# Full-width products issued as two halves of 64 output channels in a Winograd convolution

### Which function is being tuned?

```python
def _gn(v, G=32, eps=1e-5):
    g = v.reshape(B_, G, C_ // G, H_, W_)
    m = jnp.mean(g, axis=(2, 3, 4), keepdims=True)
    s = jnp.var(g, axis=(2, 3, 4), keepdims=True)
    return ((g - m) / jnp.sqrt(s + eps)).reshape(v.shape)

patches = jnp.stack([xp[:, :, i:i + Ho, j:j + Wo] for i in range(K) for j in range(K)], axis=2)
out = jnp.einsum('bkl,ok->bol', patches.reshape(Bn, C * K * K, Ho * Wo), weight) + bias[None, :, None]
x = x + out.reshape(Bn, COUT, Ho, Wo)       # conv of _gn(x)
```

### What was edited?

Units A and B take each term as two products of 128 rows by 64 output channels, on the same input columns: output channels 0 to 63 go to partitions 0 to 63 of the bank, 64 to 127 to the other half. Unit R is as before. The number of matmuls and weight loads of A and B doubles; the arithmetic stays.

```diff
             def stage_of_products(stage, t, j):
 
                 n, kp = TILES[j], j % 2
-                images = (t,) if t != R else (0, 1)
-                couts = slice(0, P) if t != R else slice(P, CH)
+                sides = (0, 1)
...
-                        terms += [(ua[:, 0, s, kx, couts], parts, 0, kx),
-                                  (ua[:, 1, s, kx, couts], parts, 0, kx),
-                                  (ua[:, 0, s, kx, couts], parts, 1, kx)]
-                    terms += [(ur[:, s, kx, couts], stacks, 0, kx) for kx in range(KX)]
-                    terms += [(ul[:, s, couts], stacks, 0, KX - 1), (us[:, s, couts], stacks, 1, 0)]
-                    for i_term, (lhs, tile_of, which, kx) in enumerate(terms):
-                        for i in images:
-                            at = slice(0, P) if t != R else slice(i * REST, (i + 1) * REST)
-                            mm = nc.tensor.matmul(ps[at, CHAINS * t + chain, 0:n * W], lhs, tile_of(i, which, kx),
+                        terms += [(ua[:, 0, s, kx], parts, 0, kx), (ua[:, 1, s, kx], parts, 0, kx),
+                                  (ua[:, 0, s, kx], parts, 1, kx)]
+                    terms += [(ur[:, s, kx], stacks, 0, kx) for kx in range(KX)]
+                    terms += [(ul[:, s], stacks, 0, KX - 1), (us[:, s], stacks, 1, 0)]
+                    for i_term, (weights, tile_of, which, kx) in enumerate(terms):
+                        for side in sides:
+                            at = slice(side * REST, (side + 1) * REST)
+                            couts, i = (at, t) if t != R else (slice(P, CH), side)
+                            mm = nc.tensor.matmul(ps[at, CHAINS * t + chain, 0:n * W], weights[:, couts],
+                                                  tile_of(i, which, kx),
                                                   start=(stage == 0 and i_term == 0),
                                                   stop=(i_term == len(terms) - 1), skip_group_check=stage > 0)
                 mm.then_inc(products, 1)
```

### What does the profiler show before the change?

The page is one execution under the profiler, slowest core; times in us unless marked ns, Lnnn a source line. Parts: engine busy times, 40 slices in busy tenths (PEclk is TensorE's granted clock), DMA queues, the critical chain, the costliest instruction groups (busy, mean ns, idle before and its releaser), DMA issues.

```text
span 1573.7 us, 49900 instructions
## 1 busy us (share of the span) xinstructions
PE 1486.1 (94%) x21764; PEld 1402.7 (89%) x21764; DVE 1359.0 (86%) x2796; ACT 909.0 (58%) x1370; POOL 0.2 (0%) x4
## 2 busy tenths in 40 slices
PE   0399999999999999999999999999999999999998
PEld 0299999899998989999998999999989999999997
DVE  5688989989897988989988798988979988898995
ACT  5375574746647466574845648475574846647342
POOL 0000000000000000000000000000000000000000
PEclk9999999999999999999999999999999999999999
DMA  7184655647366373655637266374645738365432
GB/s 221 37 223 101 194 137 148 190 111 224 95 194 168 89 233 95 196 140 145 197 108 223 81 206 170 94 229 117 188 127 165 192 93 249 78 202 152 125 98 94
DMA packets 78218, 241.05 MB, mean 153 GB/s; under 512 B 13744, under 2 KB 13872, under 8 KB 71856
## 3 DMA queue, kind: packets, MB, share of 16 engines
q1 hardware_dynamic: 78000, 237.87, 53.7%
HBM read 80.94 MB, written 77.07 MB: 100 GB/s over the span
## 4 chain that ended last, share of the span: by engine, by line
PE 50%; DVE 20%; DMA 17%; SPq 5%; ACT 4%; issue 3%; DVEq 0%; ACTq 0%
PE ps L352 48%; DMA out<-xt 9%; DMA xt<-x 8%; DVE va L628 3%; DVE xt L662 3%; DVE diff L589 2%; ACT unread L398 2%; PE ps L324 2%; DVE vr L628 2%; DVE v L615 2%; DVE rest L636 1%; DVE v L618 1%; DVE part L651 1%; ACT va L467 1%; DVE part L652 1%
## 5 line engine op out<-in xcount | busy, mean ns | idle before, releaser
L352 PE MATMUL ps<-va,ua 128*128 128x224 f16 (+3 forms) x13824 | 1100.0, 250 | 24.5 <-DVE va L628 22.1
L352 PEld LDWEIGHTS ps<-va,ua 128*128 128x128 f16 (+1 forms) x13824 | 887.4, 103 | 94.9 <-issue 57.0
L479 ACT ACTIVATE prod<-ps,unscale 128x448 f32<-128x448 f32 (+1 forms) x576 | 331.8, 584 | 504.6 <-PE ps L352 503.3
L352 PE MATMUL ps<-st,ur 128*128 128x224 f16 (+3 forms) x4608 | 489.5, 249 | 0.0
L628 DVE SCALAR_TENSOR_TENSOR va<-v,rstd,va 128x1008 f16<-128x1008 f32 (+1 forms) x128 | 184.7, 1443 | 165.1 <-ACT va L467 165.0
L352 PEld LDWEIGHTS ps<-st,ur 128*128 128x128 f16 (+1 forms) x4608 | 314.3, 103 | 2.8
L352 PE MATMUL ps<-st,ul 128*128 128x224 f16 (+3 forms) x1536 | 286.6, 248 | 1.1 <-issue 1.1
L352 PE MATMUL ps<-st,us 128*128 128x224 f16 (+3 forms) x1536 | 287.1, 248 | 0.0
L662 DVE SCALAR_TENSOR_TENSOR xt<-part,biases,xt 128x896 f32<-128x896 f32 (+1 forms) x192 | 197.2, 1027 | 0.1
L467 ACT ACTIVATE va<-v,rstd 128x1008 f16<-128x1008 f32 (+1 forms) x128 | 162.9, 1273 | 45.1 <-DVE v L620 45.1
L589 DVE TENSOR_TENSOR diff<-xt 128x896 f32<-128x896 f32 (+1 forms) x192 | 185.7, 967 | 0.7 <-DVE ul L738 0.7
(11 more groups left out here) (66 smaller groups left out, 564.4 us busy)
## 6 DMA issues: line engine op xcount, KB each, us to landing
xt<-x SPq DMA_DIRECT2D x32, 1568.0 KB, 8.5
st<-vr SPq DMA_DIRECT2D x192, 174.0 KB, 4.0
out<-xt SPq DMA_DIRECT2D x64, 448.0 KB, 5.8
xt<-x SPq DMA_DIRECT2D x32, 784.0 KB, 9.4
st<-vr SPq DMA_DIRECT2D x192, 130.5 KB, 2.4
out<-xt SPq DMA_DIRECT2D x64, 336.0 KB, 3.2
out<-xt SPq DMA_DIRECT2D x64, 224.0 KB, 3.4
st<-vr SPq DMA_DIRECT2D x64, 173.9 KB, 4.3
```

The costliest lines, as they stand in the source:

```text
L352: mm = nc.tensor.matmul(ps[at, CHAINS * t + chain, 0:n * W], lhs, tile_of(i, which, kx), start=(stage == 0 and i_term == 0), stop=(i_term ...
L479: nc.scalar.mul(prod[:, t, stage, :, 0:n], ps[:, CHAINS * t:CHAINS * (t + 1), 0:n], unscale[:, c:c + 1])\
```

### How long did it take before?

| what | value |
|---|---|
| median of three runs | 1578.83 us (1578.4 to 1590.32) |
| profiled execution, its own time | 1575.52 us |
| its span in the trace | 1573.7 us |
| granted TensorE clock over the span | 0.992 |
| TensorE matmul busy (PE) | 1486.1 us, 94% |
| TensorE weight load busy (PEld) | 1402.7 us, 89% |
| VectorE busy | 1359.0 us, 86% |
| ScalarE busy | 909.0 us, 58% |
| ScalarE idle before the sums over new images (L398), ended by the DMA of x | 58.3 us |
| instruction fetches (queues q8 and q14) | 2.79 MB and 0.39 MB |

### What was expected?

The prediction took TensorE to bound the loop: 1578.8 us less 42 us for vanished changes of form, plus 3 us for less room for new images, gives 1540 us, between 1528 and 1562 us.

### Faster or slower?

Run time went up by 1.7%.

The changed kernel takes 1609.45 us (median of four runs, 1605.13 to 1618.49) against 1583.34 us for the kernel before on the same chips: ratio 1.0169, 95% interval 1.0102 to 1.0236. It is slower, by 1.7%; 1540 us was forecast.

The account below looks back on a forecast made before the run.

Parts of the forecast that it names:

- TensorE bounds the loop, and a shorter chain shortens the end almost one for one.: Whole loop: TensorE's products fill nearly the whole span; shorter chains of 14 products shorten the end almost one for one.
- VectorE, 1359 us busy, has room: VectorE beside the faster TensorE: its 1359 us of busy time were to fit in a loop of 1460 us.
- An undisturbed pair of halves costs as much as a whole product, and the changes of form cost 0.22 us for each stage, 42 us in all.: Chains of all units: work stays as long, two form changes per stage vanish; 192 x 0.22 us = 42 us saved.
- A faster TensorE leaves less room for the new images: 3 us.: ScalarE already idles 58.3 us for newly loaded images; less room for this takes 3 us off the gain.
- The strongest way to end slower is the supply of instructions: a pair of 168 columns at 84 instead of 74 ns, 1617 us.: TensorE's queue, 56 instructions for every chain: slower pairs would add 81 us, about 1617 us; slower overall had chance 0.06.
- the short run of the rest unit: Rest unit's half products before the change: their pace may have lived on an instruction queue filled earlier.
- The range and the chances: Whole kernel: 1528 to 1562 us; chances 0.87 faster by over 1%, 0.07 within 1%, 0.06 slower.

### Why was the prediction wrong?

**The main cause.** Halves need one and a half times the instructions, and a faster TensorE needs the next images sooner. Both reach the core over the same DMA engines, which in the changed kernel are busy for 0.73 of the second of the four steps of a pair of images (step 1) and at 0.9 or more for 6 to 9 us at a time in it. Either one, instructions or images, holds TensorE there for about as long, and its clock falls afterwards. The changed kernel stops 22 times for instructions, 46.9 us in all, against 3.5 us before; with whole products in step 1 alone these stops were 1.1 us, and TensorE waited 55.6 us for the new images' means instead. The table has the kernels with all DMA work as it is, with ScalarE's sums reading weights in place of the new images (so that they wait for no load, with all DMA work kept), and with loads of one image row instead of 56 (one execution each); the kernel before took 1583 to 1590 us as the median beside the different runs.

| time in us | DMA work as it is | sums wait for no image | loads of one row |
|---|---|---|---|
| whole products | 1583 | 1550 | 1545 |
| halves | 1609 | 1601 | 1511 |
| halves, whole products in step 1 alone | 1615 | not run | not run |

Late instructions alone (the middle column) leave the halves 1601 - 1550 = 51 us behind. Late images alone (the last row, with 1.1 us of stops for instructions) give 1615 us. With the loads cut to one row neither is late, and the halves are 34 us faster. The middle column and the row of whole products in step 1 each take one of the two away, and neither brings the time of the halves under that of the kernel before, 1583 us. That both removed together would do it with the DMA work kept is not shown, as the short loads also empty the DMA engines.

**"TensorE bounds the loop, and a shorter chain shortens the end almost one for one." Wrong.** This is the step that failed: TensorE alone was taken to set the loop, while a second loop, from one load of images to the next, ran beside it at nearly the same pace. It was read from busy shares (94%) and from 24.5 us of idle time, which is the idle time before the largest group of products alone; what TensorE waited for the new images' means stands at the averages:

```profile
PE ps L324 <- ACT split_mean L408: 15.1, 10, 3.1
```

The chain of waits on the page before said otherwise too:

```profile
PE 50%; DVE 20%; DMA 17%; SPq 5%; ACT 4%; issue 3%; DVEq 0%; ACTq 0%
```

Half of the chain that set the end ran outside TensorE. With whole products and sums that wait for no image the same view says 95%, and TensorE does bound that loop; the change paid only with the loads out of the way. The loop that binds beside TensorE can be followed in the two traces, by distances within a pair of images (mean over the 14 pairs that load images; A is the unit of the first 128 channels of one image, R that of the last 64 of both):

| us | before | after |
|---|---|---|
| start of step 2 to the issue of the next load of A | 61.5 | 61.9 |
| to the issue of the load of R | 12.4 | 12.9 |
| to ScalarE's sum over R (images arrived) | 10.5 | 11.0 |
| to the last part of the means on ScalarE | 3.3 | 3.3 |
| to the start of the next step 2 | 6.2 | 8.2 |
| one pair | 93.9 | 97.2 |

The first line spans steps 2, 3 and most of step 0. TensorE gained 0.46, 0.65 and 0.69 us in these, and the load came no sooner: VectorE's last long wait, 4.2 to 4.4 us for ScalarE (which itself had waited for TensorE's products), ends 19.9 us into step 2 in both kernels, and then VectorE has in none of the 14 pairs an idle time over 0.3 us until the load is issued, in the following step 0. So "VectorE, 1359 us busy, has room" failed with it: over this stretch VectorE has none, and a TensorE that is ahead waits. 2.0 of the 3.3 us that a pair lost are in the last line, where the low clock falls: the records give 82 us at 1.2 GHz inside the loop after the change and 21 us before. The prediction had no term for the clock. Why the first three lines grew by 0.3 to 0.5 us each stays open.

**"An undisturbed pair of halves costs as much as a whole product, and the changes of form cost 0.22 us for each stage, 42 us in all." Right in kind, a little too large.** Step 3 gained 0.65 us for three stages and step 0 gained 0.69, which is 0.22 and 0.23 us for a stage. Steps 1 and 2 gain less, 0.32 us (with short loads) and 0.46 us, since the small averages between the units are whole products and now change the form themselves: with loads of one row, the chain before the averages in step 1 and these averages take 2.12 us together with halves and 1.88 us with whole products. The sum is 2.1 us for a pair, 34 us in all, the 33.7 us measured with short loads. The Trainium skill, "TensorEngine Tiling (Array Packing)", section "Tiling Modes", says that changing the mode drains TensorE; the trace agrees that a change costs time: 0.17 us from the start of the last product of one form to that of the first of the other, against 0.07 to 0.08 us within a form (168 columns).

**"A faster TensorE leaves less room for the new images: 3 us." The right wait, far too small.** ScalarE's wait for the new images rose by 102.7 - 58.3 = 44 us. In the second pair ScalarE waited 3.16 us before the change for the images of the sum over R, and 7.86 us after it:

```profile
200.44 2.82 ACT L398 ACTIVATE unread<-xt 128x3136 bf16<-128x3136 f32 x1 [3.16 <-DMA xt<-x]
```

```profile
196.96 0.54 ACT L479 ACTIVATE prod<-ps,unscale 128x336 f32<-128x336 f32 x1
205.36 2.82 ACT L398 ACTIVATE unread<-xt 128x3136 bf16<-128x3136 f32 x1 [7.86 <-DMA xt<-x]
```

**"The strongest way to end slower is the supply of instructions: a pair of 168 columns at 84 instead of 74 ns, 1617 us." The right supply, another mechanism.** No undisturbed chain grew: 1.04 us for 14 pairs, 74 ns each, in all three units, so the short run of the rest unit did not live on an earlier queue. That its 1617 us lies near the measured 1609 us is luck. The instructions come in blocks instead, and what is late is a whole block. TensorE's 65,032 loads and products are 256 for each of the 254 blocks of 16 KB. From 191.67 us, where it resumes after a stop, to the stop at about 201 us, the timeline counts 256 products and as many weight loads, 512 instructions or exactly two blocks; the next block's transfer began at 202.87 us in the DMA records, with the engines full since 194 us. Halves use up a block in about 4.7 us (56 instructions in 1.04 us); before the change a block lasted about 7.4 us (224 instructions in a stage of 6.45 us), and the same full DMA engines cost only 3.5 us of such stops. In all 22 stops of the changed kernel TensorE resumed 1.3 to 1.5 us after the end of a block's transfer, and 19 of the 22 come before the same product, counted from the start, as a stop in the kernel of halves whose sums wait for no image. With the ends of blocks counted off from these stops, a block's transfer began 0.2 us (median) after TensorE had started on the block before it, and up to 7.9 us after; with short loads the longest was 4.4 us. The Trainium skill, "Advanced Engine Details and Errata", section "ISA Cache", gives 16 KB or 256 instructions for a line and two lines; the trace agrees, by 254 blocks of 16 KB for 65,032 instructions and by the 512 instructions between two stops. The same section's 128 KB on TensorE would be eight such blocks; the trace shows no more than two at hand.

**The range and the chances.** The range reached to 1562 us, because the supply was given little weight. It was weighed as a rate that the rest unit had already stood, and not as blocks on DMA engines that are full for microseconds at a time, in one step out of four above all.

### What carries over to other kernels?

Before taking time off the engine with the highest busy share, read the chain of waits: 50% for TensorE meant that another loop ran beside it at nearly the same pace. The share itself is no measure of what will follow; in a run that was the same kernel in effect it was 42%. An edit that raises the count of instructions also raises the demand on the DMA engines; compare the time that a block of instructions lasts with the longest stretch in which the DMA queues are full. Where removing one suspected cause changes nothing, another may stand behind it at the same place; remove each alone and both together before ruling on either, and keep the rest of the load on the machine in each.

### What did the runs show of the hardware that was not expected?

- A stop of TensorE in mid-loop costs more than its length: 46.9 us of stops for instructions and 20.8 us of waits for ScalarE in the changed kernel went with some 82 us at the 1.2 GHz level, where a chain of 168 columns takes 1.96 us instead of 1.04 us. By this ratio the 82 us hold some 39 us of loss (an estimate); with the stops and waits that is some 105 of the 107 us by which the span of 1616.7 us exceeds the 1509.5 us of the halves with short loads.
- As forecast, and now in all three units: side-by-side halves of 64 output channels, each with a weight load of its own, run at the pace of whole products as long as instructions come: 74 ns for a pair of 168 columns and 99 ns for one of 224.
- Instruction blocks showed no preference over data: with the DMA engines at 0.96 to 0.99 of their time, a block that was needed at 201 us began its transfer at 202.87 us and let TensorE go on at 205.71 us, though all blocks together took 1.0% of the DMA engines.
